# Splitting each key block's preparation inside an attention loop into six smaller inserts, with a new order of the first loads

## What was changed

The transposes of a block, formerly one insert, are two of half size at consecutive pairs, and so are the keys; with the two halves of the values, which were halves already, six inserts stand at six consecutive pairs (3 to 8, 11 to 16, 19 to 24). The key parts are split and loaded by halves, eight loads for a block and not four. VectorE's order is rewritten to follow: the rows of the following block are centred after the first transposes are copied out, normalised and clipped after the second, and squared after the block's keys are split and its first values kept. `LOG_AT` moves with it. Ahead of attention, the first bf16 part of block 0's keys is sent before the q parts, the row of shifts is issued by ScalarE's queue and no longer by SyncE's, and two of the `keep_warm` groups are 4 and 6 long in place of 8 and 8.

```diff
@@ -49,13 +49,17 @@
 
 ORDER = [(b, g, t) for b in range(NB) for g in range(NG) for t in range(TPB)]
 
-TRANSPOSE_AT = {3: 1, 11: 2, 19: 3}
-KEYS_AT = {4: 1, 12: 2, 20: 3}
-VALUES_AT = {6: (1, 0), 7: (1, 1), 14: (2, 0), 15: (2, 1), 22: (3, 0), 23: (3, 1)}
-LOG_AT = {5: 1, 19: 2, 35: 3}
-
-
-def values_before(b):
+TRANSPOSES, KEYS, VALUES = range(3)
+
+
+INSERT_AT = {}
+for _b, _pair in ((1, 3), (2, 11), (3, 19)):
+    for _i, _what in enumerate((TRANSPOSES, TRANSPOSES, KEYS, KEYS, VALUES, VALUES)):
+        INSERT_AT[_pair + _i] = (_what, _b, _i % 2)
+LOG_AT = {4: 1, 21: 2, 37: 3}
+
+
+def before(b):
 
     return 2 * b - 1 if b else 0
...
+        def bank_of(what, b, half):
+
+            pair = next(pair for pair in INSERT_AT if INSERT_AT[pair] == (what, b, half))
+            return free_bank(pair, 0)[:, 0:QT]
...
@@ -265,30 +263,29 @@
             sp.wait_ge(S["ones_bf_ready"], 1)
             sp.dma_start(K_op[PARTS:P:KS, 0, 0, :], ones_bf[0:RT, :]).then_inc(K_loaded[0][0], 16)
             sp.wait_ge(S["Q_zero"], 1)
+            sp.wait_ge(S["k_hi"], 1)
+            load_part(0, 0)
             sp.wait_ge(S["q_hi"], 1)
             sp.wait_ge(S["q_mid"], 1)
             sp.wait_ge(S["q_low"], 1)
             load_q(0)
-            sp.wait_ge(S["k_hi"], 1)
-            load_part(0, 0)
             sp.wait_ge(S["k_mid"], 1)
             load_part(0, 1)
             sp.wait_ge(S["k_low"], 1)
             load_part(0, 2)
-            sp.wait_ge(S["shift_ready"], 1)
-            sp.dma_start(Q_op[PARTS:P:RT, :, 0, :], shift_bf).then_inc(S["shift_in"], 16)
             sp.wait_ge(S["parts_ones"], 1)
             for g in range(1, NG):
                 load_q(g)
-                load_k(0, g)
+                load_k(0, g, slice(0, BT), K_loaded[0][g])
             for dst, src in ((wg_i, wgt), (wu_i, wut), (wd_i, wdt)):
                 sp.dma_start(dst, src).then_inc(S["ffn_in"], 16)
             for b in range(1, NB):
-                sp.wait_ge(S["k_hi"], b + 1)
-                sp.wait_ge(S["k_mid"], b + 1)
-                sp.wait_ge(S["k_low"], b + 1)
-                for g in range(NG):
-                    load_k(b, g)
+                for half in range(2):
+                    sp.wait_ge(S["k_hi"], before(b) + half + 1)
+                    sp.wait_ge(S["k_mid"], before(b) + half + 1)
+                    sp.wait_ge(S["k_low"], before(b) + half + 1)
+                    for g in range(NG):
+                        load_k(b, g, slice(QT * half, QT * (half + 1)), K_half_loaded[b - 1][g][half])
 
             def attend(p):
...
@@ -394,6 +391,9 @@
             act.activation(shift_f, shift_f, ACT.Exp, scale=0.5).then_inc(S["bound"], 1)
             act.wait_ge(S["rest_ps"], 1)
             act.activation(mod[:, 2 * D:4 * D + 2], bank(7)[:, 0:2 * D + 2], ACT.Identity).then_inc(S["gates_sb"], 1)
+            act.wait_ge(S["Q_zero"], 1)
+            act.wait_ge(S["shift_ready"], 1)
+            act.dma_start(Q_op[PARTS:P:RT, :, 0, :], shift_bf).then_inc(S["shift_in"], 16)
 
             def attend(p):
...
@@ -450,20 +450,12 @@
             keep_warm(8, bank(5))
             pe.wait_ge(S["v_ready"], 1)
 
-            def transposes(b):
-
-                if b:
-                    pe.wait_ge(S["exped"], 2 * pair_of(TRANSPOSE_AT, b))
-                    pe.wait_ge(S["v_ready"], 2 * b + 1)
-                else:
-                    pe.wait_ge(S["scales_ready"], 2)
-                for t in range(TPB):
-                    if t == TPB // 2:
-                        pe.wait_ge(S["v_ready"], 2 * b + 2)
-                    to = transposes_bank(b)[:, P * t:P * (t + 1)] if b or t < 2 else bank(6)[:, P * (t - 2):P * (t - 1)]
-                    ins = pe.transpose(to, sp_tm[:, TPB * b + t, :], ident_sb)
-                    if t % 2:
-                        ins.then_inc(S["vT_ps"], 1)
+            def transposes(b, half, to):
+
+                pe.wait_ge(S["v_ready"], 2 * b + half + 1)
+                for t in range(2):
+                    ins = pe.transpose(to[:, P * t:P * (t + 1)], sp_tm[:, TPB * b + 2 * half + t, :], ident_sb)
+                ins.then_inc(S["vT_ps"], 1)
 
             def values(b, to, these=range(TPB)):
...
@@ -494,9 +488,9 @@
                 .then_inc(S["rest_ps"], 1)
             keep_warm(6, bank(4))
             pe.wait_ge(S["k_low"], 1)
-            keep_warm(8, bank(4))
+            keep_warm(4, bank(4))
             pe.wait_ge(S["shift_ready"], 1)
-            keep_warm(8, bank(4))
+            keep_warm(6, bank(4))
 
             def score(p, pair):
...
@@ -511,16 +505,19 @@
                 if p == 0 and t == 0:
                     if b == 0:
                         pe.wait_ge(Q_loaded[g], 16 * PARTS)
-                    pe.wait_ge(K_loaded[b][g], 16 * KS if b == 0 and g == 0 else 16)
+                        pe.wait_ge(K_loaded[0][g], 16 if g else 16 * KS)
+                if p == 0 and b:
+                    pe.wait_ge(K_half_loaded[b - 1][g][t // 2], 16)
                 if pair:
                     pe.wait_ge(S["exped"], STEPS * p + 2 * pair - 1)
-                if p == 0 and pair - 1 in TRANSPOSE_AT:
-                    pe.wait_ge(S["vT_dve"], TRANSPOSE_AT[pair - 1] + 1)
-                if p == 0 and pair - 1 in KEYS_AT:
-                    pe.wait_ge(S["k_kept"], KEYS_AT[pair - 1])
-                if p == 0 and pair - 1 in VALUES_AT:
-                    of, half = VALUES_AT[pair - 1]
-                    pe.wait_ge(S["v_done"], values_before(of) + half + 1)
+                if p == 0 and pair - 1 in INSERT_AT:
+                    what, of, half = INSERT_AT[pair - 1]
+                    if what == TRANSPOSES:
+                        pe.wait_ge(S["vT_dve"], before(of) + half + 1)
+                    if what == KEYS:
+                        pe.wait_ge(S["k_kept"], 2 * (of - 1) + half + 1)
+                    if what == VALUES:
+                        pe.wait_ge(S["v_done"], before(of) + half + 1)
                 for k in range(2):
                     for n in range(PARTS):
                         for i in range(GH):
@@ -534,8 +531,8 @@
 
                 b, g, t = ORDER[2 * pair]
                 pe.wait_ge(S["exped"], STEPS * p + 2 * pair + 2)
-                if p == 0 and g == 0 and t == 0:
-                    pe.wait_ge(S["v_done"], values_before(b + 1))
+                if p == 0 and g == 0:
+                    pe.wait_ge(S["v_done"], before(b) + t // 2 + 1 if b else 1)
                 for k in range(2):
                     kt = TPB * b + t + k
                     for i in range(GH):
@@ -549,17 +546,19 @@
 
             def insert(pair):
 
-                if pair in TRANSPOSE_AT:
-                    transposes(TRANSPOSE_AT[pair])
-                if pair in KEYS_AT:
-                    b = KEYS_AT[pair]
-                    pe.wait_ge(S["exped"], 2 * pair)
-                    pe.wait_ge(S["vT_dve"], b + 1)
-                    pe.matmul(keys_bank(b), wk_sb, vT[:, b % 2, :], start=True, stop=True).then_inc(S["k_ps"], 1)
-                if pair in VALUES_AT:
-                    b, half = VALUES_AT[pair]
-                    pe.wait_ge(S["exped"], 2 * pair)
-                    values(b, values_bank(b, half), range(2 * half, 2 * half + 2))
+                if pair not in INSERT_AT:
+                    return
+                what, b, half = INSERT_AT[pair]
+                to = bank_of(what, b, half)
+                pe.wait_ge(S["exped"], 2 * pair)
+                if what == TRANSPOSES:
+                    transposes(b, half, to)
+                if what == KEYS:
+                    pe.wait_ge(S["vT_dve"], before(b) + half + 1)
+                    pe.matmul(to, wk_sb, vT[:, b % 2, QT * half:QT * (half + 1)], start=True, stop=True)\
+                        .then_inc(S["k_ps"], 1)
+                if what == VALUES:
+                    values(b, to, range(2 * half, 2 * half + 2))
 
             def place(p, half):
...
@@ -748,24 +747,38 @@
                     else:
                         vec.did(ins)
 
-            def k_left(b, of):
-                dve.wait_ge(S["k_hi"], b + 1)
-                dve.tensor_tensor(rk[:, :], of, k_parts[:, b, 0, :], ALU.subtract).then_inc(S["k_left"], 1)
-
-            def k_low(b):
-                dve.wait_ge(S["k_mid"], b + 1)
-                dve.tensor_tensor(k_parts[:, b, 2, :], rk[:, :], k_parts[:, b, 1, :], ALU.subtract)\
-                    .then_inc(S["k_low"], 1)
+            def k_left(n, of, hi, to):
+                dve.wait_ge(S["k_hi"], n)
+                dve.tensor_tensor(to, of, hi, ALU.subtract).then_inc(S["k_left"], 1)
+
+            def k_low(n, left, mid, to):
+                dve.wait_ge(S["k_mid"], n)
+                dve.tensor_tensor(to, left, mid, ALU.subtract).then_inc(S["k_low"], 1)
+
+            def split_keys(b, half):
+
+                n = before(b) + half + 1
+                of = slice(QT * half, QT * (half + 1))
```

(140 more changed lines are left out.)

## The computation

```python
h = _layernorm(x) * (1 + ca) + sa                # x: 1 x 2048 x 128
v = _log_map_approx(mu, h)
q, k, vv = (v @ W.T for W in (Wq, Wk, Wv))       # each split in 16 heads of 8
sc = einsum('bhqd,bhkd->bhqk', q * g(h), k) / sqrt(8)
out = einsum('bhqk,bhkd->bhqd', softmax(sc), vv)
x = x + ga * project_static(project_static(mu) + 0.1 * (out @ Wo.T))
h = _layernorm(x) * (1 + cb) + sb
x = x + gb * ((silu(h @ wg.T) * (h @ wu.T)) @ wd.T)
```

## Baseline

| what | value |
|---|---|
| measured time, median of 3 runs | 129.25 us (129.16 to 129.53) |
| the profiled execution's own time, and its span | 129.5 us, 127.7 us |
| spans of the cores | 124.8 to 127.7 us |
| TensorE busy (matmul) | 105.3 us, 82% |
| ScalarE busy | 74.8 us, 59%, of which 62.2 in 64 exponentials of 1021 ns |
| VectorE busy | 67.0 us, 52% |
| first and last exponential start | 29.9 us, 105.9 us |
| gaps of ScalarE in front of exponentials, block 1's preparation | 0.84, 0.89, 2.77, 1.85 us |
| the same, block 2's preparation | 0.57, 0.89, 2.93, 0.47 us |

### Its profile

One profiled execution on the slowest core, in us unless ns is written; L12 is line 12 of the kernel. 1 busy time (PEld: TensorE's weight loads), 2 busy tenths in 40 slices (PEclk: granted clock), 3 DMA queues, 4 the chain that ended last, 5 costly groups with the idle time before them and its releaser, 6 DMA issues.

```text
span 127.7 us, 3569 instructions; the slowest of 8 cores (124.8 to 127.7 us)
## 1 busy us (share of the span) xinstructions
PE 105.3 (82%) x1502; PEld 55.2 (43%) x1502; DVE 67.0 (52%) x272; ACT 74.8 (59%) x94; POOL 21.6 (17%) x22
## 2 busy tenths in 40 slices
PE   5799947996999939999992999999999998776920
PEld 1144515543454514545442545456545454323810
DVE  6465788895175975032597422362910206787710
ACT  4013626506986926698790899868899998001300
POOL 8930560016031035000003500000000000021000
PEclk9999999999999995999999999999999999999997
DMA  3379200223480160000015000007000000000010
GB/s 73 73 161 288 89 0 0 57 59 92 104 201 25 26 143 3 5 0 5 3 31 133 5 0 5 0 5 158 11 0 5 0 5 0 0 5 0 0 49 0
DMA packets 5413, 5.81 MB, mean 45 GB/s; under 512 B 900, under 2 KB 4756, under 8 KB 5396
## 3 DMA queue, kind: packets, MB, share of 16 engines
q1 hardware_dynamic: 5108, 5.43, 17.3%
q10 hardware_dynamic: 288, 0.14, 0.5%
HBM read 2.73 MB, written 0.13 MB: 22 GB/s over the span
## 4 chain that ended last, share of the span: by engine, by line
PE 45%; ACT 21%; DVE 18%; issue 4%; POOL 3%; DMA 3%; DVEq 0%; ACTq 0%
ACT probs L403 18%; PE ps L528 12%; PE ps L544 11%; PE ps L422 7%; DMA cols<-columns_dram 3%; PE ps L558 3%; PE ps L471 2%; PE ps L624 2%; DVE h_tm L699 2%; DVE h_tm L694 2%; PE ps L464 2%; DVE junk_dve L705 1%; POOL pair_root L322 1%; POOL tail_small L342 1%; DVE rk L753 1%
## 5 line engine op out<-in xcount | busy, mean ns | idle before, releaser
L403 ACT ACTIVATE probs<-ps 128x1024 f32<-128x1024 f32 x64 | 62.2, 1021 | 19.6 <-PE ps L528 18.5
L544 PE MATMUL ps<-probs,V_op 128*32 128x256 f32 x512 | 35.1, 393 | 1.2 <-ACT probs L403 0.5
L528 PE MATMUL ps<-Q_op,K_op 32*128 32x256 bf16 x768 | 26.9, 270 | 7.2 <-DVE V_op L764 4.3
L528 PEld LDWEIGHTS ps<-Q_op,K_op 32*128 32x128 bf16 x768 | 17.7, 92 | 22.2 <-issue 14.1
L422 PE MATMUL ps<-ones_bf 128*128 128x512 bf16 x74 | 21.0, 432 | 2.9 <-DVE ones_bf L664 1.5
L544 PEld LDWEIGHTS ps<-probs,V_op 128*32 128x32 f32 x512 | 13.5, 110 | 15.7 <-ACT probs L403 5.2
L422 PEld LDWEIGHTS ps<-ones_bf 128*128 128x128 bf16 x74 | 7.7, 109 | 13.2 <-issue 4.1
L322 POOL TENSOR_TENSOR small<-small,half 128x4 f32<-128x4 f32 x4 | 4.0, 1009 | 41.5 <-DVE small L711 41.5
L342 POOL TENSOR_TENSOR tail_small<-tail_small,half 128x2 f32<-128x2 f32 x1 | 0.8, 801 | 39.9 <-DVE tail_small L932 39.9
L322 POOL TENSOR_TENSOR pair_root<-pair_in,half 128x8 f32<-128x8 f32 x4 | 6.5, 1637 | 4.4 <-DVE pair_in L726 4.4
L471 PE MATMUL ps<-w_att_sb,vT 128*128 128x128 f32 x32 | 5.8, 314 | 0.0
(11 more groups left out here) (147 smaller groups left out, 107.2 us busy)
## 6 DMA issues: line engine op xcount, KB each, us to landing
K_op<-k_parts SPq DMA_DIRECT2D x15, 128.0 KB, 2.7
x_tm<-x_dram SPq DMA_DIRECT2D x4, 256.0 KB, 4.9
Q_op<-q_parts SPq DMA_DIRECT2D x12, 48.0 KB, 2.0
wmod_sb<-wmod_dram SPq DMA_DIRECT2D x1, 256.0 KB, 5.7
w_att_sb<-w_att_dram SPq DMA_DIRECT2D x1, 192.0 KB, 5.2
wg_f<-wgt_dram SPq DMA_DIRECT2D x1, 192.0 KB, 2.7
wu_f<-wut_dram SPq DMA_DIRECT2D x1, 192.0 KB, 3.3
wd_f<-wdt_dram SPq DMA_DIRECT2D x1, 192.0 KB, 4.2
```

The source lines that it names most:

```text
L403: act.activation(probs[:, j % PROBS, :], score_slot(j), ACT.Exp).then_inc(S["exped"], 1)
L528: ins = pe.matmul(score_slot(2 * pair + i // 2)[:, i % 2, QT * k:QT * (k + 1)], K_op[rows, b, g, P * (t + k):P * (t + k + 1)], Q_op[rows, ...
L544: ins = pe.matmul(sums(g)[32 * i:32 * (i + 1), :], V_op[:, kt, VW * h:VW * h + 32], probs[:, (2 * pair + i // 2) % PROBS, at:at + QT], sta ...
```

## Measured

Run time went down by 3.4%.

The changed kernel takes 125.0 us (median of 4 runs, 124.7 to 125.05) beside 129.39 us for the kernel before on the same chip: a ratio of 0.966, with a 95% interval of 0.963 to 0.970. In some executions the cores of one die run slower, so the ratios, and from the experiments on the times too, leave those out (here one of 131.98 us of the kernel before, without which its median is 129.25 us). Each profiled program falls into three parts that can be read on every core.

| part | before | after | difference |
|---|---|---|---|
| from the start of `sqq<-qg` (ScalarE) to the first exponential | 9.29 | 8.47 | -0.8 |
| the loop, from the first exponential to ScalarE's table load behind the last | 76.98 | 70.59 | -6.4 |
| the end, from that table load to the last instruction | 20.0 | 23.15 | +3.1 |

A forecast was written before the change was run, and what follows sets the result against it. The prediction took the attention loop to bound the kernel, with ScalarE's exponentials and TensorE almost equally loaded. 129.25 less 6.8 (loop) and 0.6 (ahead of attention) gave 121.9; it predicted 122.0 us, range 120.4 to 125.2 us.

The forecast's parts named there:

- The loop, 6.8 us forecast: Attention loop: ScalarE's gaps before scores in three blocks fall from 13.7 to 6.9 us, saving 6.8 us.
- the inserts' own cost: Attention loop: TensorE's inserts take 3.1 us a block, each of six pairs hides 0.18; 2.3 us a block expected to remain.
- the last block: Block 3 of the loop, 2.5 us of gaps, no following block for VectorE: gains nearly nothing.
- Ahead of attention, 0.6 us forecast: Before the loop: four constant matmuls fewer remove 0.9 us if the shift row lands in time; 0.6 us counted.
- The strongest counter-case: Loop: late half key loads and held-back small copies stall some 2.5 us a block; about 130.0 us; chance of slower 0.04.
- The tail is unchanged: After the attention loop: the change was expected to alter nothing, so no time was counted.

## Looking back

### Why the prediction was right in its range, and which step failed

**Main cause.** The change makes the kernel 4.4 us faster (125.0 against 129.4 us) because TensorE no longer waits for VectorE inside the attention loop: the loop fell from 77.0 to 70.6 us on most cores, and 3.1 us of that were lost again at the end of the program. The gaps of 2.77 and 2.93 us in ScalarE's row of exponentials, where a block's value copy stood behind one long stretch of VectorE, became 0.47 us. With VectorE's stretch put back and all six inserts kept, the kernel took 133.0 us and its loop 78.3 to 80.9 us, longer than before the change. With VectorE's new order but whole transposes and keys the loop was 72.0 us on most cores (keys one pair later than before the change) or 72.65 us (keys at their old pair). So with the new order in place and the inserts whole, 4.3 to 5.0 of the 6.4 us are there; the splitting brings a further 1.4 to 2.0; and the splitting without the order only harms: the six inserts stand later, so more of the stretch lies in front of the values.

**The loop, 6.8 us forecast, 6.4 measured.** The prediction set the inserts' own cost apart (an insert's length less about 0.18 us) from the time that VectorE held the banks. It held: after the change an insert of 0.63 us is followed by a gap of 0.46, one of 0.37 by 0.19, and the gaps sum to 7.2 us for three blocks, where 6.9 was forecast. It held for the last block too, which was to gain nearly nothing: four gaps of 0.57, 0.89, 0.53 and 0.47 us before, six of 0.37, 0.20, 0.46, 0.46, 0.47 and 0.47 after, 2.5 and 2.4 us. Two things it did not see. One is that the size of a copy matters where VectorE is busy with the following block: with the keys whole and at the old pair, the gap behind them was 1.34 us and not 0.89. The other is what the gap of 1.85 us before the change was, which it added up but gave no cause: TensorE's granted clock, at half from 48 to 51 us behind the first long wait. On the two cores whose clock stayed full this gap was 0.47 us and the loop 75.5 us. So on the other six cores about 1.5 of the 6.4 us are a consequence of the long wait and not the wait itself. After the change the clock was full in the whole loop on all eight cores.

**Ahead of attention, 0.6 us forecast, 0.8 measured, by luck.** The prediction said that four constant matmuls fewer remove 0.9 us, and took 0.6 of it. But two groups of 8 and 8 became 4 and 6, which is six fewer: 16 in 3.45 us where 22 took 4.75, so 1.3 us. From one fixed instruction of ScalarE to the first exponential it was 9.3 us on six cores and 10.3 on two before, and 8.0 and 9.0 us after, four cores each, which is 1.3 less in either group. Only because more cores fell into the later group is the median saving 0.8 us; in the run with four instructions more in skipped code three were late, and the median saving was 1.3 us. Whether the earlier sending of the keys and the shifts was needed for it was not tried by itself.

**The strongest counter-case**, late half loads of keys and small copies held back, did not come: after the change TensorE's weight loads wait for a key load once in the loop, for 0.4 to 0.9 us, on five cores, and not at all on the other three, the profiled slowest among them. It was a real danger. With the keys inserted whole at pair 5 the loads bunched, the weight loads waited 2.8 us for keys on one core, and its loop took 74.0 us where the others took 72.0 to 72.3. (The time of 130.0 us that the prediction gave for this case is not its own sum, 121.9 and three times 2.5, which is 129.4.)

**The step that failed: "The tail is unchanged".** The computing of the tail is unchanged (15.3 and 15.4 us), but the end of the program is 3.1 us longer, and this is as large as the whole difference between the forecast 121.9 and the measured 125.0 us. TensorE's program got 19 more instructions, waits, and its closing semaphore came 2.8 to 3.2 us after those of all other engines, where it had come with them. Two runs show that the layout of TensorE's code does it, in both directions. With four more instructions in a part of TensorE's program that is jumped over, the changed kernel took 122.4 us and its end 20.4 us in place of 23.15. With nineteen in the same part, the old kernel took 132.5 us beside 129.6 us, and its end was 23.0 us in place of 20.0. In the two kernels with the long end, 16 KB were moved behind TensorE's drain, its last instruction but one, on all eight cores, with every engine idle; in the other two, nothing was. That the drain and the closing semaphore, the last instruction, lie in different pieces of the instruction stream, and that the second piece was fetched only when it was needed, is inferred from this; no trace shows the addresses. The Trainium skill, "Runtime: NRT & Kernel Launch", section "Instruction fetch mechanics", states that instructions come in blocks of 16 KiB, or 256 instructions, and that a taken branch out of the window makes the engine wait for a fetch. The trace agrees: one move of 16 KB, and a jump that took TensorE 3.3 to 4.2 us on every core, before and after. The same section calls the cost of crossing a block's boundary mostly hidden; here it was about 3 us soon after the jump, and the measurement decides.

The time lies in the range of 120.4 to 125.2 us by only 0.2 us: the range was just wide enough for an error of 3.1 us in a term that the prediction set to nothing.

### What to carry to other kernels

Where one engine's copies release banks for another, keep each long piece of unrelated work out of the stretch in front of such a copy: moving 3.9 us of VectorE's work to other places between the copies was worth more here than cutting the inserts. Cut the inserts themselves only together with that order, and spread the loads that depend on them. When the measured time misses the sum by a few microseconds on all cores alike, look behind the last computing instruction: if one engine's last semaphore comes alone, a handful of instructions added or removed in a part that is not run shows whether it is the layout of the code.

### What the runs showed of the hardware

- A jump of TensorE over its second pass took 3.3 to 4.2 us on every core, before the change and after it, where those of the other engines took 0.05 to 0.08. Core 3 before the change and core 7 after it:

```profile
L640 PEldq COMPARE_BRANCH  x1: 4222/4222/4222, 123.2 to 123.2; - x1
```

```profile
L639 PEldq COMPARE_BRANCH  x1: 3628/3628/3628, 116.3 to 116.3; - x1
```

  What looks like a fetch behind it cost another 2.7 to 3.3 us, by core, in the kernels with the long end: it was not hidden, although the code runs on straight from there. The Trainium skill, "Advanced Engine Details and Errata", section "Control Flow Timing", gives about 108 ns for a compare and branch; TensorE's measured 3,628 ns decides here, as do the 45 to 76 ns of the other engines.
- TensorE's granted clock fell to half, 1.2 of 2.4 GHz, after TensorE had idled from 45 to 48 us in the kernel with VectorE's stretch put back. A product step then took 1.86 us in place of 1.00, so one wait of 3.56 us brought a second gap of 2.05 us.
- The length of the idle time alone did not decide it. In the kernel before, TensorE idled 1.98 us in block 1 on all eight cores, and the clock then fell on six and stayed full on two; in block 2 it idled 2.33 us on all eight, and the clock fell on none. Cores 3 and 0 behind block 1's idle time (length, PE, PEld, DVE, ACT and POOL busy, then granted clock, DMA share, GB/s):

```profile
49.00:50.00 1.00, 1.00 (x10) 0.44 (x13) 0.42 (x1) 1.00 (x2) 1.00 (x1) 0.50 0.03 8
```

```profile
49.00:50.00 1.00, 1.00 (x16) 0.71 (x20) 0.93 (x6) 1.00 (x2) 0.23 (x1) 1.00 0.03 8
```
